# A third score bank, row maxima transposed later, and inputs transposed earlier in a fused attention and feed-forward kernel

**Profiler page.** How to read it: one execution, slowest core, us unless ns; L and a number is a source line. 1 busy time by engine, 2 the same in 40 slices (tenths; PEclk the granted TensorE clock), 3 DMA queues, 4 the chain that set the end, 5 groups by cost and what they waited for, 6 DMA issues and landing times.

```text
span 325.0 us, 8585 instructions
## 1 busy us (share of the span) xinstructions
PE 259.2 (80%) x3356; PEld 192.1 (59%) x3362; DVE 231.7 (71%) x681; ACT 184.0 (57%) x296; POOL 129.3 (40%) x215
## 2 busy tenths in 40 slices
PE   0673749789789699889979978997787887998994
PEld 0552527567566476566657657665555655676773
DVE  5271764849667967876786698778899865879771
ACT  3160562788376537645663763763444657675872
POOL 8401306734203350710350170059638531785440
PEclk9998765987999999999999999999799989999998
DMA  8946995956551421341153034015100000011112
GB/s 244 220 132 168 329 227 143 272 120 180 151 133 37 134 76 42 83 135 47 30 142 94 5 100 130 3 43 146 46 8 6 2 3 2 16 50 33 50 48 67
DMA packets 25656, 31.70 MB, mean 98 GB/s; under 512 B 3120, under 2 KB 21808, under 8 KB 25136
## 3 DMA queue, kind: packets, MB, share of 16 engines
q1 hardware_dynamic: 24512, 30.16, 34.2%
q10 hardware_dynamic: 1104, 0.98, 1.0%
HBM read 16.79 MB, written 3.15 MB: 61 GB/s over the span
## 4 chain that ended last, share of the span: by engine, by line
PE 42%; DVE 24%; DMA 13%; ACT 12%; issue 4%; SPq 3%; POOL 1%; ACTq 1%; DVEq 0%; POOLq 0%
PE psum L450 7%; DMA q_aug<-nm_rows 7%; PE psum L555 6%; DVE neg_max L1096 5%; ACT probs L774 4%; PE psum L463 4%; PE psum L512 4%; DMA q_aug<-in_L_ffn_w_dram 3%; PE psum L671 3%; DVE neg_max L1094 3%; PE psum L693 3%; PE psum L439 2%; PE psum L683 2%; ACT q_split L735 2%; PE psum L564 2%
## 5 line engine op out<-in xcount | busy, mean ns | idle before, releaser
L774 ACT ACTIVATE probs<-psum 128x512 f32<-128x512 f32 x128 | 71.4, 596 | 57.6 <-PE psum L512 39.8
L1094 DVE TENSOR_REDUCE neg_max<-psum 128x3 f32<-128x192 f32 x128 | 44.5, 348 | 40.4 <-PE psum L488 39.7
L1096 DVE TENSOR_REDUCE neg_max<-psum 128x2 f32<-128x320 f32 x128 | 61.3, 479 | 0.0
L962 POOL TENSOR_TENSOR q_split<-wq_both,q_split 64x1024 bf16<-64x1024 f32 x7 | 14.9, 2124 | 101.8 <-ACT q_split L747 101.8
L512 PE MATMUL psum<-q_aug,k_aug 121*128 121x128 bf16 x384 | 42.9, 227 | 11.8 <-DMA q_aug<-nm_rows 5.1
L512 PEld LDWEIGHTS psum<-q_aug,k_aug 121*128 121x128 bf16 x384 | 26.9, 101 | 25.6 <-ACT probs L774 11.8
L483 PE MATMUL psum<-k_aug,q_aug 118*128 118x64 bf16 x128 | 26.1, 204 | 15.3 <-DVE neg_max L1096 8.3
L450 PE MATMUL psum<-act_t,wq_both 128*128 128x256 f32 x128 | 34.1, 407 | 3.1 <-ACT act_t L728 2.5
L488 PE MATMUL psum<-k_aug,q_aug 118*128 118x160 bf16 x128 | 31.0, 243 | 0.0
L486 PE MATMUL psum<-k_aug,q_aug 118*128 118x160 bf16 x128 | 31.0, 243 | 0.0
L483 PEld LDWEIGHTS psum<-k_aug,q_aug 118*128 118x128 bf16 x128 | 13.0, 102 | 27.3 <-DVE neg_max L1096 13.7
(11 more groups left out here) (122 smaller groups left out, 555.8 us busy)
## 6 DMA issues: line engine op xcount, KB each, us to landing
q_aug<-q_split SPq DMA_DIRECT2D x48, 128.0 KB
k_aug<-k_split SPq DMA_DIRECT2D x48, 92.0 KB
q_aug<-in_q_const_dram SPq DMA_DIRECT2D x3, 1280.0 KB, 10.9
k_aug<-in_k_const_dram SPq DMA_DIRECT2D x3, 920.0 KB, 14.4
ctx_in<-in_ctx_dram SPq DMA_DIRECT2D x8, 256.0 KB, 3.8
q_aug<-in_L_ffn_w_dram SPq DMA_DIRECT2D x2, 1024.0 KB, 9.8
out_dram<-k_aug SPq DMA_DIRECT2D x16, 128.0 KB, 1.7
v_stage<-v_scratch SPq DMA_DIRECT2D x8, 192.0 KB
```

What stands on the lines that cost most here:

```text
L774: nc.scalar.activation(probs[:, t % 2, grp, :], bank_t[grp % 2], ACT.Exp).then_inc(exp_done, 1)
L1094: nc.vector.tensor_reduce(neg_max[:, 0:3, hk:hk + 1], bank[:, 0:192].rearrange("p (a b) -> p a b", a=3), AX.X, ALU.max, negate=True)
L1096: nc.vector.tensor_reduce(neg_max[:, 3:5, hk:hk + 1], bank[:, 192:512].rearrange("p (a b) -> p a b", a=2), AX.X, ALU.max, negate=True).the ...
```

**Starting point.**

| What | Value |
|---|---|
| Time, median of 3 runs | 326.34 us (325.86 to 327.35) |
| Profiled execution: its own time / its span | 326.87 us / 325.0 us |
| TensorE matmul busy | 259.2 us (80%) |
| VectorE busy | 231.7 us (71%) |
| ScalarE busy | 184.0 us (57%) |
| GpSimd busy | 129.3 us (40%) |
| Chain that ended last, by engine | PE 42%, DVE 24%, DMA 13%, ACT 12% |
| Mean granted TensorE clock | 0.945 of full speed |

**Computes.**

```python
def layer(x, ctx):                        # x, ctx: (16, 128, 256)
    xn = layernorm(x)
    q = heads(concat([ctx, xn], -1) @ Wq, 32)
    k = concat([rep(heads(ctx @ Wsk, 8)), rep(heads(xn @ Wk, 8))], axis=2)
    v = concat([rep(heads(ctx @ Wsv, 8)), rep(heads(xn @ Wv, 8))], axis=2)
    scores = q @ k.T / sqrt(8) + bias     # linear in distance, per head
    wei = softmax(where(mask, scores, -inf))
    x = x + merge(wei @ v) @ Wo
    h = gelu(bitlinear(layernorm(x), w1)) # rows rounded to int8, weights to -1, 0, 1
    return x + bitlinear(h, w2)           # w1: (1024, 256), w2: (256, 1024)
```

**Change tried.** The scores now go round three banks: the two of before, and the bank of the query projection (even sequences, u = 1) or of the keys (odd sequences, u = 0), once those have been emptied. In the half u = 0 the heads are issued one place earlier from the third on. The transposes of a sequence's maxima move from the end of its half step to the next half step, behind two or three heads of scores and the first three of nine pieces of values, and ScalarE's copy moves with them; VectorE now adds the residual before it splits the maxima. The inputs of pair J are transposed at the end of step J - 1 and in the first place of step J, where they stood in places 2 and 3, and ScalarE normalises them half a step earlier. The groups of transposed scores are laid out anew: three of each four hold only full 128-column blocks, the fourth all the narrow ones. Some weight transposes come later; the last four tiles of the feed-forward's input have their maxima taken one by one; one `up` is issued earlier, and two of the four transposes of quantised rows go to other banks.

```diff
@@ -182,6 +182,7 @@
         bank_q = psum[:, 6, :]
         bank_k = psum[:, 7, :]
         bank_tr_b = bank_tr.bitcast(BF16)
+        bank_xq = [bank_k, bank_k, bank_tr, bank_pv]
...
+        HEADS = ({0: (0,), 1: (1, 2), 2: (3,), 3: (4,), 4: (5,), 5: (6,), 6: (7,)}, {k: (k,) for k in range(8)})
         T_STEPS = {4: (0,), 5: (1, 2), 6: (3, 4), 7: (5, 6), 8: (7,)}
         Q_STEPS = {4: (0, 1), 5: (2,), 6: (3,)}
-        WEIGHT_STEPS = {(2, 1): {6: 0, 9: 1}, (3, 0): {5: 2, 8: 3}}
+        WEIGHT_STEPS = {(2, 1): {8: 0, 10: 1}, (3, 0): {8: 2, 10: 3}}
@@ -273,6 +275,11 @@
...
+        def score_bank(s, hk):
+            return (bank_s[0], bank_s[1], bank_q if s % 2 == 0 else bank_k)[hk % 3]
@@ -433,7 +440,7 @@
                 wait(pe, xn_ready, 2 * J + b + 1)
                 wait(pe, ctx_in_s[J % 2], 16 * (J // 2 + 1))
                 wait(pe, act_t_out, 2 * J + b)
-                wait(pe, nm_t_out, 2 * J - 3)
+                wait(pe, nm_t_out, 2 * J - 4)
@@ -476,8 +483,17 @@
             def scores(hk, s):
-                wait(pe, s_max, 8 * s + hk - 1)
-                out = bank_s[hk % 2]
+                if hk < 2:
+                    wait(pe, s_max, 8 * s + hk - 1)
+                elif hk > 2:
+                    wait(pe, s_max, 8 * s + hk - 2)
+                elif s % 2 == 0:
+                    wait(pe, q_rest_s, min(s // 2 + 2, NPAIR))
+                else:
+                    wait(pe, v_out, min((s + 3) // 2, NPAIR))
+                    if s == NB - 1:
+                        pe.wait_ge(xq_t_out, 1)
+                out = score_bank(s, hk)
@@ -503,37 +519,44 @@
...
-                head_a = 2 * (grp // 2)
+                first = 4 * (grp // 4)
...
+                if grp % 4 < 3:
+                    for n in range(4):
+                        hk, i = first + (4 * (grp % 4) + n) // 3, 1 + (4 * (grp % 4) + n) % 3
+                        mm = pe.matmul(out[:, P * n:P * n + P], k_row(rows, t, hk)[:, UNIT * (i - 1):UNIT * (i + 1)],
+                                       queries(hk, i), start=True, stop=True)
                 else:
-                    main(head_a + 1, 2, 0)
...
-                    mm.then_inc(st_done, 1)
...
+                    for two in range(2):
+                        for e in range(2):
+                            for src in range(2):
+                                at, hk = 64 * e + 32 * src, first + 2 * two + e
+                                pe.matmul(out[at:at + 32, P * two:P * two + P],
+                                          k_row(rows, t, hk)[:, BLK * src:BLK * src + BLK], queries(hk, 0),
+                                          start=True, stop=True, tile_position=(0, at))
+                    for two in range(2):
+                        for quad in range(4):
+                            hk, i = first + 2 * two + quad % 2, 2 + quad // 2
+                            left = LEFT[i - 2]
+                            mm = pe.matmul(out[32 * quad:32 * quad + 32, P * (2 + two):P * (3 + two)],
+                                           k_row(rows, t, hk)[:, left:left + BLK], queries(hk, i), start=True, stop=True,
+                                           tile_position=(0, 32 * quad))
+                mm.then_inc(st_done, 1)
...
+            PIECES = [(1, 0), (2, 0), (3, 0), (1, 1), (2, 1), (3, 1), (0, 2), (2, 3), (3, 4)]
+            def place(c, i, kind):
+                if kind < 2:
+                    n = 3 * (2 * (c % 2) + kind) + i - 1
+                    return 4 * (c // 2) + n // 4, n % 4
+                return 4 * (c // 2) + 3, c % 2 + (2 if kind > 2 else 0)
@@ -544,9 +567,10 @@
...
-                grp, col, i, kind = PIECES[n]
+                i, kind = PIECES[n]
...
-                    mov = probs[:, b, 2 * c + grp, P * col:P * col + P].rearrange("p (g q) -> p g q", g=G)
+                    grp, col = place(c, i, kind)
+                    mov = probs[:, b, grp, P * col:P * col + P].rearrange("p (g q) -> p g q", g=G)
@@ -580,13 +604,20 @@
                         if k in (2, 3) and has_v:
                             for n in range(3 * k - 3, 3 * k):
                                 values(n, pv)
-                        if k < 8 and has_s:
-                            scores(k, s)
+                        if has_s:
+                            for hk in HEADS[u].get(k, ()):
+                                scores(hk, s)
+                        if k == 0 and u == 0 and 0 < J < NPAIR:
+                            transposes(1, J)
+                        if s == NB and k == 0:
+                            maxima(s - 1, J)
                         if k == 1 and has_v:
                             for n in range(3):
                                 values(n, pv)
+                        if k == 1 and 0 <= s - 1 < NB - 1:
+                            maxima(s - 1, J)
                         if u == 0 and has_a:
-                            if k in (2, 3):
+                            if k in (2, 3) and J == 0:
                                 transposes(k - 2, J)
@@ -616,6 +647,7 @@
                             transpose_xq(2)
                         if at == (NPAIR + 2, 0) and k == 9:
                             turn(0, 0)
+                            up(3, 1)
                             project_out(pv)
@@ -623,8 +655,8 @@
...
-                    if has_s:
-                        maxima(s, J)
+                    if u == 1 and J + 1 < NPAIR:
+                        transposes(0, J + 1)
@@ -646,9 +679,13 @@
                 pe.wait_ge(xq_ready, g + 1)
                 pe.wait_ge(v_out, NPAIR)
                 wait(pe, xq_t_out, g)
+                if g == 1:
+                    pe.wait_ge(s_max, 8 * NB - 2)
+                if g == 2:
+                    pe.wait_ge(nm_t_out, NB)
                 if g == 3:
                     pe.wait_ge(x1_ready, NB)
-                dst = (bank_k if g < 3 else bank_pv).bitcast(BF16)
+                dst = bank_xq[g].bitcast(BF16)
@@ -677,7 +714,7 @@
...
                 if n == 0:
-                    pe.wait_ge(xq_t_out, 3)
+                    pe.wait_ge(xq_t_out, 2)
@@ -686,7 +723,7 @@
...
                 if n == 0:
-                    pe.wait_ge(nm_t_out, NB)
+                    pe.wait_ge(xq_t_out, 3)
@@ -695,7 +732,7 @@
             def step(i):
                 for lag, stage in ((0, up), (2, turn), (3, down)):
-                    if 0 <= i - lag < NB:
+                    if 0 <= i - lag < NB and (stage, i) != (up, 3):
@@ -795,10 +832,11 @@
                 for u in range(2):
                     has_a, has_s, has_t, has_v = active(J, u)
                     s = 2 * J - 3 + u
-                    if u == 0 and has_a and J > 1:
-                        normalise(J, 0)
-                        normalise(J, 1)
                     for k in range(1, 12):
+                        if u == 0 and 0 < J < NPAIR and k == 1:
+                            empty_transposes(J, 1)
+                        if 0 <= s - 1 < NB and k == 1:
+                            max_rows(s - 1)
@@ -810,8 +848,8 @@
...
-                        if u == 0 and has_a and k in (2, 3):
-                            empty_transposes(k - 2)
+                        if (J, u) == (0, 0) and k in (2, 3):
+                            empty_transposes(J, k - 2)
@@ -820,20 +858,23 @@
                         if u == 0 and has_a and k == 7:
                             high_part_of_q()
                         if u == 1 and 0 < J < NPAIR and k == 1:
-                            middle_part_of_q()
                             high_part_of_k()
                             v_side_from_bank()
+                            middle_part_of_q()
                         if u == 1 and has_a and k == 3 and J > 0:
                             middle_part_of_k()
                         if u == 1 and has_a and k == 4:
                             v_from_bank()
+                        if u == 1 and 0 < J < NPAIR - 1 and k == 7:
+                            normalise(J + 1, 0)
+                            normalise(J + 1, 1)
...
                             weights_out(WEIGHT_STEPS[J, u][k])
-                    if has_s:
-                        max_rows(s)
+                    if u == 1 and J + 1 < NPAIR:
+                        empty_transposes(J + 1, 0)
@@ -1005,8 +1045,10 @@
                 for n in range(4 * g + first, 4 * g + last):
                     ins = nc.gpsimd.tensor_scalar(xn2[:, n % 4, :], x_all[:, n, :], mv2[:, n, 0:1], rstd2[:, n:n + 1],
                                                   ALU.subtract, ALU.mult)
-                if last == 4:
+                if g < 3:
                     ins.then_inc(xn2_ready, 1)
+                else:
+                    ins.then_inc(xn2_tile, 1)
@@ -1090,7 +1132,7 @@
             def maximum(hk, s):
                 wait(dve, s_done, 8 * s + hk + 1)
-                bank = bank_s[hk % 2]
+                bank = score_bank(s, hk)
@@ -1143,7 +1185,10 @@
                 wait(dve, wo_done, t + 1)
```

(43 more changed lines are left out.)

**Effect.** Change in run time: +7.4%.

The changed kernel takes 350.74 us (median of 4 runs, 347.79 to 351.84), against 326.1 us for the kernel before on the same chip: a ratio of 1.0738 (95% interval 1.0691 to 1.0785). It is 7% slower, 24.6 us, where 322 us had been forecast.

What follows compares the result with a forecast made beforehand. TensorE was taken as fullest, 24.46 of 27.65 us per pair. 2.18 less 1.4 leaves 0.8 us per pair, 5.5 over seven; 2 lost draining, 1 regained in feed-forward: about 4.5 less, 322 us, range 314 to 328.

Steps and rivals of the forecast that it cites:

- 2.18 us per pair won: TensorE's steady pair: waits for split maxima (1.03 us), transposed inputs (0.46) and a score bank (0.69) go nearly whole.
- 1.4 us of the move laid bare: Steady pair: later maxima uncover their move before the transposed scores, costing 1.4 us of the 2.18 us won.
- 2 us in the draining: While the attention drains, less work hides the move; a later start of about 1 us in two half steps costs 2 us.
- 0.8 us of the move laid bare in the first half: Half u = 0: gap of 7.0 us less the 0.46 us wait, shift nearer 2 us; 0.8 us of move bared.
- 4.92 us had been counted: Move of the maxima before the transposed scores: taken as 4.92 us, with the 0.59 us copy 5.5 us in all.
- In the second half, where 0.6 us was forecast: Half u = 1: move hidden with 0.8 us to spare, maxima about 1.4 us later, so about 0.6 us bared.
- 1 us of gain on the feed-forward end: Last feed-forward tiles: their finer maxima may give back about 1 us.
- The named way to the other side: Move uncovered by 1.4 us in each of 16 half steps: 22 us against 17 won, 331 us; slower given 0.17.

**Why the prediction was wrong.**

**The main cause.** The changed kernel is 24.6 us slower because the inputs are turned half a step earlier, and with the maxima transposed later this bares the move of the maxima. With the inputs alone put back the kernel took 329.8 us (1.0074 of before), instead of 350.74 (1.0738). The loss comes by two ways. The larger is the move: with the wait for the layer-norm factors removed by using other factors the kernel still took 343.13 us, and with the transposed scores made not to need the move as well, 321.36 us, 21.8 us less, where the same edit took only 3.4 us from the kernel before. The smaller is the wait for the factors, 7.6 us (350.74 to 343.13). By the ratios, each to the kernel before on the same chip, the factors cost 2.4% and the move 6.0% more than before, and the remainder of the change gains 1.0%: 7.4% in all. These shares go by the order in which the two were removed; in the changed kernel itself TensorE's waits for the move had grown from 5.1 to 19.7 us, and those for ScalarE's exponentials from 5.1 to 20.0, of which other factors left 10.7.

**The step that failed.** The prediction weighed each part of the change by itself against the kernel before: 2.18 us per pair won, 1.4 us of the move laid bare, and 2 us in the draining. The earlier inputs had no cost in it, only a gain, and the filling of the pipeline had no term. The runs showed that the earlier inputs cost 21 us beside the later maxima, and the trace that 13.7 of the 23.6 us more of span lie in the filling, 8.3 in the eight half steps behind it.

**"Three waits of 2.18 us per pair go nearly whole": wrong.** In a steady pair of the changed kernel the wait for the split maxima, 1.03 us, went. The one for the transposed inputs, 0.46 us, came back as 0.66 us, since both transposes use one bank and the second waits until ScalarE has emptied it. The one for a score bank, 0.69 us, came back as 0.87 us for VectorE's `o_t`. A third bank lets TensorE run ahead of VectorE's reductions, but the output projection then waits for VectorE. The net was 1.03 and 0.69 and 0.46 less 0.66 and 0.87, or 0.65 us per pair. Even that went: the waits for ScalarE's exponentials in the pair rose from 0.64 to 1.43 us, 0.64 of it at the narrow group of the new layout.

**"0.8 us of the move laid bare in the first half": near only for a kernel without the earlier inputs.** With the inputs put back it was 0.94 us. I had set the later maxima against the work that stood behind them before. But the same change takes two input transposes (0.4 us or more each) out of that stretch and puts them ahead of the maxima, in the bank that the maxima need too. TensorE reached the transposed scores 1.97 and 3.43 us early in two steady pairs. The move was longer as well: 5.37 and 6.83 us there, where 4.92 us had been counted. In the second half, where 0.6 us was forecast, no wait for the move showed in these pairs.

**The clock was left out of the sum.** After the 1.97 us wait the granted clock stood at 0.53, and four matmuls that take 1.07 us at full clock took 1.66; after the 3.43 us wait they took 1.99. What this costs shows with the transposed scores made not to need the move: beside the waits TensorE's busy time fell, from 262.2 to 252.2 us for as many matmuls, as the mean clock rose from 0.919 to 0.949. That is 10.0 of TensorE's microseconds, in a run that became 21.8 us shorter. The size fits the clock, by an estimate: with two levels, 2.4 and 1.2 GHz, the two means and the spans of 342.0 and 319.4 us make some 55 and 33 us at the lower one, and 22 us at half the speed cost up to 11. In the changed kernel the cost does not show in the total, since the new layout had made TensorE's work shorter: its busy time is 261.4 us, against 259.2 before, and without the move 252.2, against 260.7. The Trainium skill describes the case in "TensorE: Matmul & The Clock Gate", section "HAM oscillation — how this bites in real kernels": a loop in which TensorE waits for a DMA in every turn can start each turn at the lower clock. The trace agrees in part: the clock was at 0.50 to 0.53 behind the waits of 1.97 and 3.43 us, but it stayed at 1.00 behind one of 1.55 us in the next pair.

**The wait for the layer-norm factors was not seen.** Normalising half a step earlier had no cost in the sum. But the factors of the later sequences came at 114.05 us in the kernel before and were used at 114.42. Moved ahead of exponentials in ScalarE's program, the normalising waited 3.46 and 6.41 us, and TensorE stood idle 5.81 us behind the second. Using other factors took 7.6 us off, less than the 9.9 us of waits. The second of these half steps then fell from 22.5 to 14.9 us, but the first only from 24.8 to 23.2: there TensorE's busy time rose from 16.65 to 18.59 us, at a granted clock of 0.67 instead of 0.79, and another wait showed, for the load of the output weights (0.34 us).

**The ends.** I put 2 us of loss on the draining and 1 us of gain on the feed-forward end. From the thirteenth maxima to the copy of the last the changed kernel took 1.3 us more. The end gained 3 us: from the copy of the last maxima to the end of the span it was 63.1 us, against 66.2. The named way to the other side, the move uncovered in every half step, had part of the mechanism and too small a size, 331 us: it left out the earlier inputs, the clock and the factors. Nor was it every half step, since the second halves of the two pairs above had no bare move.

**What stays open.** With inputs and maxima both at their old places the kernel took 338.39 us (1.0324), so the rest of the change loses by itself and needs the later maxima to hide it. Its trace shows the waits for the split maxima grown from 9.7 to 17.6 us, in a steady pair from 1.03 to 1.68 us with the residual now ahead of the split; the share of each part was not measured. Nor was the move's own length tested, only what waiting for it costs.

**What to carry to other kernels.**

When a wait is hidden behind other work, list that work by name; a change that delays the start of the transfer and another that moves the covering work away can each be harmless alone and costly together. Here, against 338.39 us with neither, the kernel took 338.65 us with the inputs earlier, 329.8 with the maxima later, and 343.13 with both. Before an operation moves ahead in an engine's program, look up when its inputs arrive and what stands behind it: 0.4 us of room was not half a step. And price a bared wait on TensorE with the matmuls behind it, since the clock may fall after it (10.0 us of busy time here). And look at the filling of a pipeline by itself: the steady pairs held only a third of this loss.

**What the runs showed of the hardware.**

A wait of 1.97 us, with TensorE busy up to it, was followed by a granted clock of 0.53; one of 0.94 us at the same place, with the inputs put back, was not followed by any drop. I had not expected so short a wait to cost the clock. But the length alone does not decide: the clock stayed at 1.00 behind waits for the move of 1.55 us in the changed kernel and of 2.01 us in the one with other factors.

The move of the maxima, 24 KB, took 5.37 and 6.83 us on the chain of the changed kernel while other transfers ran (DMA share 0.57 and 0.56 over these two), and 2.31 us with a share of 0.08:

```profile
160.16 5.37 DMA q_aug<-nm_rows
...
190.79 6.83 DMA q_aug<-nm_rows
...
286.13 2.31 DMA q_aug<-nm_rows
```

So its length went with what else was being moved, and a change of schedule can change that as well; no run varied the other transfers alone.
